# Two attention stages of an eight-stage network: order of the keys' load, the split of x from PSUM, weight tiles split in two, two buffers for the rotation

### Which function is being tuned?

```python
x = x + L0_attn_a(layernorm(x), Wq, Wk, Wv, Wo)          # touched
x = x + L0_ffn(layernorm(x), ...)
x = x + L0_attn_b(layernorm(x), ...)
x = x + L0_ffn(layernorm(x), ...)
x = x + L1_attn_a(layernorm(x), Wq, Wk, Wv, Wg, Wo, Ws1, Ws2, bs2, g_norm_weight)   # touched
x = x + L1_ffn(layernorm(x), ...)
x = x + L1_attn_b(layernorm(x), ...)
x = x + L1_ffn(layernorm(x), ...)

def L0_attn_a(x, Wq, Wk, Wv, Wo):
    q, k, v = (x @ W.T).reshape(b, s, H, DH) for each of Wq, Wk, Wv
    scores = clip(einsum('bqhd,bkhd->bhqk', q, k) / sqrt(DH), -1024, 1024)
    scores = scores + slope[h] * key_position, and -inf where key > query
    z = einsum('bhqk,bkhd->bqhd', softmax(scores), v)
    return einsum('bqhd,ohd->bqo', z, Wo.reshape(d, H, DH))

def L1_attn_a(hs, ...):
    q, k = rope(hs @ Wq.T), rope(hs @ Wk.T)     # rope: x * cos + (halves of x swapped) * (-sin, sin)
    v, g = hs @ Wv.T, hs @ Wg.T
    s = clip(hs @ Ws1.T @ Ws2.T + bs2, -32, 32)                 # 64 slots per head
    es, enz = exp(s), exp(-cumlogsumexp(s))
    A  = causal(q @ k.T * scale)
    qv = softmax(enz * (A @ es))
    o  = causal((qv * enz) @ es.T) @ v
    return (rmsnorm(o) * g_norm_weight * g * sigmoid(g)) @ Wo.T
```

### Which lines change?

In the first stage the keys' table is sent ahead of the weight tiles, and VectorE waits for it only before the first softmax. The clipped scores are written back into their PSUM bank, and the bias addition reads them there. The plain transposed copy of x is gone from this stage. In both stages the low part of x is made in two instructions, one for each half, straight from the PSUM bank and the high part. In the fifth stage the plain copy of x is made behind the two splits; the weight tile of a head is split in two halves (q and k, then v and g), each with its own ScalarE and GpSimd instruction, and TensorE waits for the half that it needs; the first q and k projection comes ahead of the slots' small projection, and the second half of the first v and g projection behind the slots. The cosine part and the swapped part have two buffers each. The diff, without most of its unchanged lines:

```diff
 def l0_attention_loads(sh):
...
+    loads.keys, loads.keys_in = loads.constant(d["a0_keys"], [P, CAUSAL])
...
-
-    loads.keys, loads.keys_in = loads.constant(d["a0_keys"], [P, CAUSAL])
...
-    xT_banked, xT_ready, x_low = s("xT_banked"), s("xT_ready"), s("x_low")
+    xT_banked, x_high, x_low = s("xT_banked"), s("x_high"), s("x_low")
...
-        clipped, biased = sb("clipped", [P, 2, CAUSAL]), sb("biased", [P, 2, CAUSAL])
+        biased = sb("biased", [P, 2, CAUSAL])
...
-            pe.wait_ge(xT_ready, 2 * KC)
-            pe.wait_ge(x_low, 1)
+            pe.wait_ge(x_low, KC)
...
-                    pe_stay_busy(nc, sh, vb[H // 2 % 2][:, :, :], sh.xT, 3)
+                    pe_stay_busy(nc, sh, vb[H // 2 % 2][:, :, :], x_h.bitcast(F32), 3)
...
-            pe_stay_busy(nc, sh, vb[H // 2 % 2][:, :, :], sh.xT, 1)
+            pe_stay_busy(nc, sh, vb[H // 2 % 2][:, :, :], x_h.bitcast(F32), 1)
...
-            pe_stay_busy(nc, sh, zb[:, :, :], sh.xT, 4)
+            pe_stay_busy(nc, sh, zb[:, :, :], x_h.bitcast(F32), 4)
...
         def _(act):
...
-                nc.scalar.activation(x_h[:, kc, :], qkb[kc][:, 0, :], ACT.Copy).then_inc(xT_ready, 1)
-                nc.scalar.activation(sh.xT[:, kc, :], qkb[kc][:, 0, :], ACT.Copy).then_inc(xT_ready, 1)
+                nc.scalar.activation(x_h[:, kc, :], qkb[kc][:, 0, :], ACT.Copy).then_inc(x_high, 1)
...
             def clip(h):
...
-                chain.mark(nc.vector.tensor_scalar(clipped[:, h % 2, :], score[h % 2][:, 0:CAUSAL], CLIP, -CLIP,
+                chain.mark(nc.vector.tensor_scalar(score[h % 2][:, 0:CAUSAL], score[h % 2][:, 0:CAUSAL], CLIP, -CLIP,
...
             def softmax_top(h):
...
-                                                          in1=clipped[:, i, :], op0=ALU.mult, op1=ALU.add))
+                                                          in1=score[i][:, 0:CAUSAL], op0=ALU.mult, op1=ALU.add))
...
-            dve.wait_ge(xT_ready, 2 * KC)
-            nc.vector.tensor_tensor(x_l[:, :, :], sh.xT[:, :, :], x_h[:, :, :].bitcast(F32), ALU.subtract).then_inc(x_low, 1)
-            dve.wait_ge(*loads.keys_in)
+            for kc in range(KC):
+                dve.wait_ge(x_high, kc + 1)
+                nc.vector.tensor_tensor(x_l[:, kc, :], qkb[kc][:, 0, :], x_h[:, kc, :].bitcast(F32), ALU.subtract).then_inc(x_low, 1)
...
+            dve.wait_ge(*loads.keys_in)
...
-    xT_banked, xT_ready, x_low = s("xT_banked"), s("xT_ready"), s("x_low")
+    xT_banked, x_high, xT_ready, x_low = s("xT_banked"), s("x_high"), s("xT_ready"), s("x_low")
...
-        cosed, swapped = sb("cosed", [P, 2, S]), sb("swapped", [P, 2, S])
+        cosed, swapped = sb("cosed", [P, 2, 2, S]), sb("swapped", [P, 2, 2, S])
...
         def _(pe):
             def project_qk(h):
-                pe.wait_ge(w_low, h + 1)
+                pe.wait_ge(w_low, 2 * h + 1)
...
             def project_vg(h, j):
-                pe.wait_ge(w_low, h + 1)
+                pe.wait_ge(w_low, 2 * h + 2)
...
-            pe.wait_ge(xT_ready, 2 * KC)
+            pe.wait_ge(x_low, KC)
+            pe.wait_ge(xT_ready, KC)
+            project_qk(0)
...
-            pe.wait_ge(x_low, 1)
-            project_qk(0)
...
-            project_vg(0, 1)
...
+            project_vg(0, 1)
...
             def swap_qk(h):
...
-                if h:
-                    act.wait_ge(qk_ready, h)
-                nc.scalar.activation(swapped[0:HALF, :, :], pair[HALF:DH, :, :], ACT.Copy)
-                nc.scalar.activation(swapped[HALF:DH, :, :], pair[0:HALF, :, :], ACT.Copy).then_inc(qk_swapped, 1)
+                if h >= 2:
+                    act.wait_ge(qk_ready, h - 1)
+                nc.scalar.activation(swapped[0:HALF, h % 2, :, :], pair[HALF:DH, :, :], ACT.Copy)
+                nc.scalar.activation(swapped[HALF:DH, h % 2, :, :], pair[0:HALF, :, :], ACT.Copy).then_inc(qk_swapped, 1)
...
-            def high(h):
+            def high(h, part):
+                cols = slice(part * WV, (part + 1) * WV)
...
-                nc.scalar.activation(w_h[:, h % SPLIT, :], w[:, h % RING, 0:WO], ACT.Copy).then_inc(w_high, 1)
+                nc.scalar.activation(w_h[:, h % SPLIT, cols], w[:, h % RING, cols], ACT.Copy).then_inc(w_high, 1)
...
-            high(0)
+            high(0, 0)
...
+                nc.scalar.activation(x_h[:, kc, :], bank[:, 0:S], ACT.Copy).then_inc(x_high, 1)
+            for kc, bank in enumerate((qk_bank, vg_bank)):
+                act.wait_ge(x_low, kc + 1)
...
-                nc.scalar.activation(x_h[:, kc, :], bank[:, 0:S], ACT.Copy).then_inc(xT_ready, 1)
-            high(1)
+            high(0, 1)
+            high(1, 0)
...
-            high(2)
+            high(1, 1)
+            high(2, 0)
+            high(2, 1)
...
-                    high(t + 3)
+                    high(t + 3, 0)
+                    high(t + 3, 1)
...
             def rotate(h):
...
-                nc.gpsimd.tensor_tensor(swapped[:, :, :], swapped[:, :, :],
+                nc.gpsimd.tensor_tensor(swapped[:, h % 2, :, :], swapped[:, h % 2, :, :],
...
-            def low_w(h):
-                pool.wait_ge(w_high, h + 1)
-                pool_low(nc, w[:, h % RING, 0:WO], w_h[:, h % SPLIT, :], w_l[:, h % SPLIT, :]).then_inc(w_low, 1)
+            def low_w(h, part):
+                cols = slice(part * WV, (part + 1) * WV)
+                pool.wait_ge(w_high, 2 * h + part + 1)
+                pool_low(nc, w[:, h % RING, cols], w_h[:, h % SPLIT, cols], w_l[:, h % SPLIT, cols]).then_inc(w_low, 1)
...
-            low_w(0)
-            low_w(1)
+            low_w(0, 0)
+            low_w(0, 1)
+            low_w(1, 0)
...
-            low_w(2)
+            low_w(1, 1)
+            low_w(2, 0)
...
+            low_w(2, 1)
...
-                    low_w(t + 3)
+                    low_w(t + 3, 0)
+                    low_w(t + 3, 1)
...
             def cos_qk(h):
-                if h:
-                    dve.wait_ge(qk_ready, h)
+                if h >= 2:
+                    dve.wait_ge(qk_ready, h - 1)
...
-                nc.vector.tensor_tensor(cosed[:, :, :], pair,
+                nc.vector.tensor_tensor(cosed[:, h % 2, :, :], pair,
...
             def sum_qk(h):
...
-                nc.vector.tensor_tensor(qk[:, h % 2, :, :], cosed[:, :, :], swapped[:, :, :], ALU.add).then_inc(qk_ready, 1)
+                nc.vector.tensor_tensor(qk[:, h % 2, :, :], cosed[:, h % 2, :, :], swapped[:, h % 2, :, :], ALU.add).then_inc(qk_ready, 1)
...
-            dve.wait_ge(xT_ready, 2 * KC)
-            nc.vector.tensor_tensor(x_l[:, :, :], sh.xT[:, :, :], x_h[:, :, :].bitcast(F32), ALU.subtract).then_inc(x_low, 1)
+            for kc, bank in enumerate((qk_bank, vg_bank)):
+                dve.wait_ge(x_high, kc + 1)
+                nc.vector.tensor_tensor(x_l[:, kc, :], bank[:, 0:S], x_h[:, kc, :].bitcast(F32), ALU.subtract).then_inc(x_low, 1)
...

```

### What did one profiled run look like?

How to read it: one execution, slowest core, us unless ns; L and a number is a source line. 1 busy time by engine, 2 the same in 40 slices (tenths; PEclk the granted TensorE clock), 3 DMA queues, 4 the chain that set the end, 5 groups by cost and what they waited for, 6 DMA issues and landing times. The chain is left out here.

```text
span 763.0 us, 12982 instructions; the slowest of 8 cores (755.6 to 763.0 us)
## 1 busy us (share of the span) xinstructions
PE 688.2 (90%) x4458; PEld 593.5 (78%) x4458; DVE 537.8 (70%) x1016; ACT 467.5 (61%) x1131; POOL 428.2 (56%) x306
## 2 busy tenths in 40 slices
PE   3999999998988999779999998888599999999888
PEld 2888868995756999578988976876478878788688
DVE  2777767554524754578888775755899999999476
ACT  3655346652115665446656546447899999998344
POOL 2444256644114675546756526630578989898564
PEclk9899999999999999989999999899699999999989
DMA  6544025675002668002322602805336455653040
GB/s 189 169 147 125 2 78 172 187 232 163 1 1 57 173 188 274 12 0 71 104 71 70 178 3 77 219 13 148 115 88 103 102 104 100 101 100 67 24 142 15
DMA packets 31009, 79.82 MB, mean 105 GB/s; under 512 B 4465, under 2 KB 5873, under 8 KB 30594
## 3 DMA queue, kind: packets, MB, share of 16 engines
q1 hardware_dynamic: 30946, 79.01, 39.3%
HBM read 78.60 MB, written 0.39 MB: 104 GB/s over the span
## 5 line engine op out<-in xcount | busy, mean ns | idle before, releaser
L2079 POOL TENSOR_TENSOR ss_hc<-ss_state,ss_crow 128x1024 f32<-128x1024 f32 x64 | 148.9, 2354 | 46.7 <-DVE ss_state L2170 46.7
L178 POOL TENSOR_TENSOR f_w_l<-ffn_inputs,f_w_h 128x768 fp32r<-128x768 f32 x84 | 140.1, 1686 | 52.1 <-ACT f_w_h L705 52.0
L2170 DVE TENSOR_TENSOR_SCAN ss_state<-ss_decay,ss_dbu 128x1024 f32<-128x1024 f32 x64 | 141.8, 2268 | 0.3 <-issue 0.2
L1947 PE MATMUL ss_y<-ss_hc,ident 128*128 128x256 f32 x512 | 119.8, 385 | 6.8 <-DVE ss_rest L2109 5.8
L1947 PEld LDWEIGHTS ss_y<-ss_hc,ident 128*128 128x128 f32 x512 | 95.4, 193 | 19.3 <-issue 6.2
L2035 ACT ACTIVATE ss_decay<-ss_dt,ss_a_neg 128x256 f32<-128x256 f32 x256 | 106.7, 506 | 0.0
L171 PE MATMUL f_gu<-f_x_h,f_w_h 128*128 128x256 f32 x336 | 99.1, 295 | 3.0 <-POOL f_w_l L178 2.1
L172 PE MATMUL f_gu<-f_x_l,f_w_h 128*128 128x256 f32 x336 | 96.7, 288 | 0.0
L173 PE MATMUL f_gu<-f_x_h,f_w_l 128*128 128x256 f32 x336 | 96.5, 287 | 0.0
L705 ACT ACTIVATE f_w_h<-ffn_inputs 128x768 fp32r<-128x768 f32 x84 | 70.0, 845 | 9.1 <-PE f_out L173 8.4
L178 POOL TENSOR_TENSOR a_w_l<-attn_inputs,a_w_h 128x512 fp32r<-128x512 f32 (+1 forms) x32 | 63.0, 1971 | 22.3 <-ACT a_w_h L1526 17.7
(11 more groups left out here) (389 smaller groups left out, 1710.3 us busy)
## 6 DMA issues: line engine op xcount, KB each, us to landing
ffn_inputs<-in_f_w SPq DMA_DIRECT2D x84, 384.0 KB, 3.9
ss_crow<-ss_c_rows SPq DMA_DIRECT2D x64, 256.0 KB, 4.3
attn_inputs<-in_a_w SPq DMA_DIRECT2D x16, 640.0 KB, 4.8
attn_inputs<-in_a_w SPq DMA_DIRECT2D x16, 512.0 KB, 4.2
ffn_inputs<-in_f_hot SPq DMA_DIRECT2D x2, 704.0 KB, 10.4
attn_inputs<-in_rt_wqkvg SPq DMA_DIRECT2D x1, 1024.0 KB
attn_inputs<-in_rt_decay SPq DMA_DIRECT2D x1, 1024.0 KB, 9.9
attn_inputs<-in_rt_w_gate SPq DMA_DIRECT2D x1, 768.0 KB, 11.7
```

Of the source, the lines that this page charges most:

```text
L178: return nc.gpsimd.tensor_tensor(low, value, high.bitcast(F32), ALU.subtract)
L1947: last = nc.tensor.matmul(y[:, m, :], sh.ident[:, :], hc[:, k % DEEP, i, m, :], start=k == 0 and i == 0 and m == 0, stop=k == PAIRS - 1 an ...
L2079: nc.gpsimd.tensor_tensor(hc[:, i, 0:n, :, :], state[:, i, 0:n, :, :], crow[:, k % CROWS, 0:n, :].rearrange("p (i a) t -> p i a t", a=1).b ...
L2170: nc.vector.tensor_tensor_scan(state[:, i, :, :, :].rearrange("p i k t -> p (i k t)"), decay[:, i, :, :, :].rearrange("p i k t -> p (i k t)"),
```

### How fast was the old version?

| | |
|---|---|
| median of 3 runs | 764.36 us (762.69 to 764.71) |
| the profiled execution's own time | 765.38 us |
| its span on the slowest core (core 2) | 763.0 us |
| spans of the eight cores | 755.6 to 763.0 us |
| mean granted TensorE clock of the cores | 0.969 to 0.980 |
| busy share of the span | PE 90%, PEld 78%, DVE 70%, ACT 61%, POOL 56% |

### Did it help?

Faster: a run takes 0.85% less time than it did.

The changed kernel took 757.90 us (median of 4 runs, 756.69 to 758.62) against 764.54 us before (median of 4): 0.9915 of the time, 95% interval 0.9893 to 0.9937, 6.6 us less. The forecast was 757.7 us. In some executions of both kernels and of the experiments two or four cores ran part of the network at a lower clock, so whole times are given of executions without such cores, and lengths of stages and heads of cores without it.

A forecast was written before the change was run, and what follows sets the result against it. The prediction took TensorE to bound the steady part of both stages, with gains only at their starts: about 5.0 us in the first and 1.7 us in the fifth, together 6.7 us, giving 757.7 us, range 753.5 to 761.5.

The forecast's parts named there:

- The pause for the keys' table: First stage, ahead of the first v projection: TensorE's 3.35 us standstill goes, since VectorE's low parts are done long before.
- The price of sending the table first: First stage: dropping the plain copy of x (0.41 us) against 192 KB ahead of the first weight tile; 0.2 us gained.
- this stage's 5.0 us: First stage's forecast gain in sum: 3.35 us pause, some 1.5 us clock, 0.2 us from the copy of x.
- The clock lost to the pause: First stage, 17 to 22 us: granted clock 0.54 with 3.54 us of matmuls; full clock saves some 1.5 us.
- The fifth stage's start: Two short PSUM subtractions start the first projection about 1.9 us earlier; rotation's sum shrinks, exponential takes part back; 1.7 us.
- Splitting weight tiles and doubling buffers moves nothing that TensorE waits for later: Fifth stage past its start: split weight tiles and doubled buffers give no gain.
- the steady part is bound by TensorE alone: Steady part of both stages: TensorE busy for 55.00 of 55 us from 335 to 390 us, so the change gives nothing.

### Why was the prediction right in its total and wrong in several of its steps?

The forecast, 757.7 us from gains at the two stages' starts, met the measured 757.9 us, against 764.5 us before. The main cause of the measured gain is that TensorE no longer waits at the starts of the two attention stages; in the profiled executions the mean core gained 2.5 us in the first (96.5 to 94.0) and 2.7 us in the fifth (153.1 to 150.4). With the fifth stage's changes alone one execution took 761.8 us, so of the 6.6 us about 4 are the first stage's in the time of the slowest core.

**The pause for the keys' table (said: 3.35 us gone, as VectorE's wait moves behind the low parts): right in kind, too large in size.** The pause is gone on every core. But 3.35 us was that of the slowest core; over the eight cores it was 0.9 to 3.35 us, 2.0 us in the mean. It is where VectorE waits that counts, not the place in the queue: with the table sent last, as before the change, and the rest of the change as it is, the kernel took 757.6 us, and the first v projection started at 14.8 us instead of 17.4 without a pause.

**The price of sending the table first (said: at most as much as the copy of x gives back, 0.2 us gained on balance): wrong.** The copy's leaving, with the low part made straight from PSUM, is worth 0.6 us: where the weight tile came in time, the first projection started 2.1 us behind the stage's first transpose instead of 2.7. But the table delays the first weight tile: ScalarE's first split went from 7.07 to 8.56 us, the first projection from 9.83 to 10.68 us, so the balance is a loss of 0.9 us. Three of eight cores then ran every product at the slow pace (0.21 us apart) until 18 to 19 us, and their stage took 95.0 to 95.8 us against 92.1 to 94.1 on the others; over the eight cores the products up to the first v projection took 0.7 us longer than before. With the table sent behind the second weight tile all eight cores reached full clock by 13.0 us and the stage took 92.4 us: 4.1 us under before, where the change gained 2.5. So the term that was too large is this stage's 5.0 us: 2.0 us for the pause and 2.1 us for the clock, less 0.9 and 0.7 us, make 2.5.

What decides on a core whether its clock rises early or late was not isolated. In eight kernels, of eight cores each, ten of the 64 starts were as late as that. In each of the ten TensorE had stood idle for 0.7 to 1.4 us ahead of the first projection; of the 40 starts with a shorter idle time or none, none was late, and neither were six others in the same range and eight with a longer one.

**The clock lost to the pause (said: 1.5 us): right in kind, too small in size.** Time at the lower clock once full clock had been granted fell from 4.3 us a core to none in this stage, half of which is 2.1 us of work; with the table sent last, where TensorE pauses behind the v projection instead, it was 3.0 us. None of the five kernels with the table ahead of the third weight tile had any such time in this stage, on any core. The clipped scores' way back into PSUM was not run alone; from the first v projection on the stage was 2.2 us shorter, about what the clock accounts for.

**The fifth stage's start (said: 1.7 us): too small, and its first part credited to one cause where there are two.** The first projection started 1.88 us earlier (3.82 to 1.94 us after the stage's start, here always counted from the turning of the second half of xn), as said. But the two short subtractions from PSUM, to which the forecast gave all of it, are not enough: with them and whole weight tiles it started at 3.36 us, held by GpSimd's low part of the whole tile, so that 1.4 of the 1.88 us need the half tile. The sum of the rotation (cosine part plus swapped part, on VectorE) fell from 2.77 to 1.70 us in head 0 and from about 2.55 to 1.16 us in head 1, and head 1's scores came 3.0 us earlier (21.87 to 18.87 us).

**"Splitting weight tiles and doubling buffers moves nothing that TensorE waits for later": wrong, and with it that the steady part is bound by TensorE alone.** A sum that VectorE makes from two tiles in SBUF and GpSimd's subtraction do not run side by side: the later one is held until the earlier one has ended. With whole weight tiles VectorE's sum of the rotation starts 0.17 us ahead and takes 0.68 us; a half tile is ready earlier, GpSimd starts 0.26 us ahead, and the sum takes 1.57 us. VectorE's next cosine part then starts 1.50 us behind the sum's start instead of 1.21 us, and the head takes 8.00 us instead of 7.72, although TensorE had read as busy for 55.00 of 55 us there before the change. Against before that costs 0.28 us in each of seven heads (5, 6, 7, 9, 11, 13 and 14 of the sixteen), 2.0 us. The second buffers give back 0.12 us a head: with one buffer each the heads took 8.13 us.

Two heads gained as much, for a reason that the forecast did not see. Before the change the tenth head took 9.63 us on all eight cores: VectorE came 0.2 us late, its sum started 0.07 us behind GpSimd's whole tile and took 2.84 us. The fifteenth head took 8.08 us, with VectorE 0.35 us late. No operation in the trace explains either. Both delays stand in the two kernels with the old first stage, also with the new fifth stage (where the first of them costs nothing, since GpSimd is ahead anyway), and in none of the six with the new first stage, whole tiles in the fifth or not. So it is the new first stage's program, or the half tiles, that removes the tenth head's loss (1.6 to 1.9 us), and the new first stage's program that removes the fifteenth's (0.36 us). The gain and the loss cancel: from head 2's scores to the last output product it is 118.7 us both before and after.

The Trainium skill (SBUF — State Buffer, Who interferes with whom) says that a VectorE instruction with two SBUF inputs contends with a GpSimd instruction that reads SBUF, and that the order of issue decides which blocks. The trace agrees in both directions: the sum takes 0.68 or 2.84 us, and GpSimd's whole tile 2.36 us when first and 2.75 us when second.

The proof of this reading is that the two effects of the halves, the earlier head 1 and the held sum in the steady heads, can be had apart: with half tiles for heads 0 to 2 and whole tiles from head 3 on, head 1's scores came at 18.7 us, the steady heads took 7.72 us and the stage 147.7 to 148.6 us, 2.3 us less than the change as it stands. In the whole time that is not clear of chance: 757.3 us in one execution, against 756.7 to 758.6. So the total was met by errors that cancel, which is luck: 2.5 us too much for the mean core in the first stage, 1.0 too little in the fifth, 0.3 us lost in the other stages, and about 1.6 us that the forecast did not speak of. Of these 1.6 us, 0.6 is that the mean core gained 5.6 us over all executions and 5.0 in the profiled ones; two half microseconds are the slowest core's standing nearer to the others (2.8 to 2.3 us, no more than single executions differ by) and a shorter time outside the slowest core's span (2.0 to 2.4 us before, 1.8 after, cause not known).

### What carries over to other kernels?

Move a wait to where its data is first used before changing the order of the transfers: with the wait moved and the table still last in the queue the kernel was as fast (757.6 us) as with the table first (757.9 us), and sending 192 KB ahead of the first tile delayed the first projection by 0.9 us. Where VectorE reads two SBUF tiles beside GpSimd, look at which of them starts first in a steady round, since a tenth of a microsecond decides over 0.9 to 2.2 us; an instruction split in two is good where the other engine is already waiting and bad where it makes the lock go to the wrong engine. A stage start should be judged from all eight cores, not from the slowest one's rows: the pause that read 3.35 us there was 2.0 us in the mean. A total that comes out right says little of its terms.

### What was not expected of the hardware?

- A start of 0.07 us behind GpSimd instead of 0.17 us ahead turned a sum of 0.68 us into one of 2.84 us and a head of 7.73 us into one of 9.63 us, at the same head on all eight cores. What made VectorE 0.2 us late there was not found. One lead: in the trace of before this delay and the one of 0.35 us in the fifteenth head stand ahead of VectorE's 828th and 956th records on every core, its waits counted, which is 128 apart, and the new first stage has one record more, so that every later instruction moves by one place. No run tested it.
- The profile's granted clock reads 1.00 for core 0 of after from 12 to 17 us, while its products of 256 columns start 0.21 us apart, as they do at a granted 0.5. In these traces the column starts to tell only once full clock has been granted, and the pace of the products has to be read with it.
